# Experts and closing stage joined in one block, with norm statistics behind the expert tiles and loops written out

## The edit

The closing block is gone; its work is appended to each engine's program in the expert block. The steps over expert tiles are written out in Python instead of a hardware loop, and the expert numbers of ten tiles are packed in two words of three bits per tile, read once per eight tiles and unpacked by shift and mask. The norm statistics of head pair i (16 in all) run behind expert tiles 4i to 4i+4: the squares on ScalarE, then sum, guard and two half reciprocals on VectorE. The roots are taken after the experts, all in four instructions. The eight chunks have a buffer each for expert rows, in the room of the expert weights, and for residual rows, which are loaded during the expert tiles. `On` and `OnT` and the PSUM banks of the closing stage are doubled. The residual rows are added by GpSimd instead of VectorE.

```diff
+    words = in_block.rearrange("p i (w n) -> p (i w) n", n=PER_WORD)
+    then(nc.vector.tensor_tensor(words, words, place_of..., ALU.mult))
+    then(nc.vector.tensor_reduce(word_sums, words, AX.X, ALU.add))
+    nc.vector.tensor_copy(expert_words[:, :, 0:2], word_sums...)
...
     def load(i):
-        eng.load(registers, expert_rows[0:1, bass.ds(i, 1), :]...)
-        return [bass.RuntimeValue.of_register_unchecked(r, min_val=0, max_val=E - 1) for r in registers]
+        eng.load(registers, expert_words[0:1, bass.ds(i, 1), 0:2]...)
+        words = [bass.RuntimeValue.of_register_unchecked(r, ...) for r in registers]
+        return [((words[n // PER_WORD] >> EXPERT_BITS * (n % PER_WORD)) & (E - 1)
+                 ).with_bounds(min_val=0, max_val=E - 1) for n in range(BLOCK + 2)]
...
     step(0, 0, load(0))
-    with eng.Fori(0, NIT3 - 2) as it:
-        e = load(it)
-        step(it, 1, e)
-        step(it, 2, e)
-    e = load(NIT3 - 2)
-    for n in (1, 2, 3, 4):
-        step(NIT3 - 2, n, e)
+    last = SLOT_TILES // BLOCK - 1
+    for j in range(last + 1):
+        e = load(j)
+        for n in range(1, BLOCK + 1):
+            step(j * (BLOCK // 2), n, e)
...
+    # SyncE
+    for c in range(NCH):
+        sp.wait_ge(y_ready, seen(4 * c + 1, 0))
+        sp.dma_start(xr[c][:], x_v[c]).then_inc(xr_loaded, 16)
+    for u in range(2):
+        sp.wait_ge(y_stored[u], 16 * (NIT3 + 1))
+    for c in range(NCH):
+        for k in range(TOP_K):
+            sp.dma_start(yg[c][:, :, k, :], y_v[k, c]).then_inc(y_loaded[c], 16)
+    for c in range(NCH):
+        sp.wait_ge(res_ready, c + 1)
+        sp.dma_start(out_v[c], xr[c][:]).then_inc(stored, 16)
...
+    # GpSimd, behind the last scatter
+    pool.wait_ge(xr_loaded, 16 * NCH)
+    for c in range(NCH):
+        pool.wait_ge(gated, c + 1)
+        nc.gpsimd.tensor_tensor(xr[c][:], yg[c][:, :, 1, :], xr[c][:], ALU.add).then_inc(res_ready, 1)
...
+    # TensorE, behind the last tile
+    turn_norms(0)
+    turn_norms(1)
+    for c in range(NCH):
+        project(c)
+        if c + 2 < NCH:
+            turn_norms(c + 2)
...
     # ScalarE
         act_out(it, n)
+        squares(2 * it + n)      # every 4th tile: Square of VO[:, i], 128x512
...
+    act.wait_ge(inverted, 2 * NIT)
+    for b in range(B):
+        nc.scalar.activation(of, of, ACT.Sqrt, scale=gain ** 2).then_inc(norm_ready, 1)
+    nc.scalar.activation(silu_table[:], ident[:, 0:1], ACT.Silu)
+    turned_out(0)
+    turned_out(1)
+    for c in range(NCH):
+        first_expert(c)
+        out_curve(c)
+        if c + 2 < NCH:
+            turned_out(c + 2)
...
     # VectorE
         output(it, n - 1, e)
+        norms(2 * it + n)
...
+        if part == 0:
+            nc.vector.tensor_reduce(norm[:, i, :], sq[:].rearrange("p (a c) -> p a c", c=GROUP), AX.X, ALU.add)
+        if part == 1:
+            nc.vector.scalar_tensor_tensor(out=per_head, in0=d1e[:, i]..., scalar=GROUP * RMS_EPS, in1=per_head, ...)
+        if part >= 2:
+            half = norm[:, i, (part - 2) * NORMS // 2:(part - 1) * NORMS // 2]
+            nc.vector.reciprocal(half, half).then_inc(inverted, 1)
...
+    normalise(0)
+    normalise(1)
+    for c in range(NCH):
+        second_expert(c)
+        if c + 2 < NCH:
+            normalise(c + 2)
+        finish(c)
```

More of the change, by code:

```diff
@@ L39 @@
 KB_UNIT = 4
+BLOCK = 8
+PER_WORD = (BLOCK + 2) // 2
+EXPERT_BITS = 3
 def credited(it, per, event):
@@ L110 @@
 SORT_ITS = T // P * TOP_K // NP
+NORM_TILES = 4
+NORMS = QT * 2 * DH // GROUP
 SORT_AT = {1: (0, 1), 2: (2,), 3: (3, 4), 4: (5,), 5: (6, 7)}
@@ L181, in build @@
         rcmp = routing(SLOT_TILES * (E + 1))
-        expert_rows = sb("expert_rows", [P, SLOT_TILES // 2, 4], I32)
+        place_of = routing(PER_WORD)
+        word_sums = routing(SLOT_TILES // BLOCK * 2)
+        in_block = routing(SLOT_TILES // BLOCK * (BLOCK + 2)).rearrange("p (i n) -> p i n", n=BLOCK + 2)
+        expert_words = sb("expert_words", [P, SLOT_TILES // BLOCK, 4], I32)
         Qs_first = sb("Qs_first", [P, 2, S], F32R)
@@ L311, in _ @@
                                             ).then_inc(consts_done, 1)
+                    for n in range(PER_WORD):
+                        nc.gpsimd.memset(place_of[:, n:n + 1], float(1 << EXPERT_BITS * n)).then_inc(consts_done, 1)
                     nc.gpsimd.tensor_copy(count_f, count_i[:]).then_inc(const_step, 1)
@@ L493, in _ @@
                     low_weights(1)
-                    dve.wait_ge(consts_done, 6)
+                    dve.wait_ge(consts_done, 6 + PER_WORD)
                     dve.wait_ge(w_loaded, 80)
@@ L547, in _ @@
                     then(nc.vector.tensor_reduce(rcmp[:, SLOT_TILES * E:], cs, AX.X, ALU.add))
[L548 to L552, removed]
+                    of_tile = rcmp[:, SLOT_TILES * E:].rearrange("p (i n) -> p i n", n=BLOCK)
+                    NR = SLOT_TILES // BLOCK
+                    nc.vector.tensor_scalar(in_block[:, :, 0:BLOCK], of_tile, float(E - 1), None, ALU.min)
+                    nc.vector.tensor_scalar(in_block[:, 0:NR - 1, BLOCK:], of_tile[:, 1:, 0:2], float(E - 1), None,
+                                            ALU.min)
+                    then(nc.vector.memset(in_block[:, NR - 1:NR, BLOCK:], 0.0))
+                    words = in_block.rearrange("p i (w n) -> p (i w) n", n=PER_WORD)
+                    then(nc.vector.tensor_tensor(words, words, place_of.unsqueeze(1).broadcast_to(
+                        [P, 2 * NR, PER_WORD]), ALU.mult))
+                    then(nc.vector.tensor_reduce(word_sums, words, AX.X, ALU.add))
+                    nc.vector.tensor_copy(expert_words[:, :, 0:2], word_sums.rearrange("p (i w) -> p i w", w=2))
                     dve.wait_ge(odds_ready, 1)
@@ L646, in _ @@
                         pe.sem_inc(parts_stored[i], 16)
-                    pe.wait_ge(consts_done, 6)
+                    pe.wait_ge(consts_done, 6 + PER_WORD)
                     def turn_rows(b, h):
@@ L1243, in build @@
             ys = [sb(f"ys{u}", [P, D], where=ph) for u in range(2)]
+            norm = sb("norm", [P, NIT, NORMS], where=ph)
+            sq = sb("sq", [P, QT * 2 * DH], where=ph)
+            d1e = sb("d1e", [P, NIT, QT, 2], where=ph)
+            xr = [sb(f"xr{c}", [P, CT, D], where=ph) for c in range(NCH)]
+            On = [sb(f"On{u}", [P, CT, D], where=ph) for u in range(2)]
+            OnT = [sb(f"OnT{u}", [P, CT, HC, P], where=ph) for u in range(2)]
+            silu_table = sb("silu_table", [P, 1], where=ph)
+            words = CT * TOP_K * D
+            gub_room = gub_sb[:].rearrange("p e n -> p (e n)")
+            dn_room = dn_sb[:].rearrange("p c e n -> p (c e n)")
+            gu_room = gu_sb[:].rearrange("p c e n -> p (c e n)")
+            room = [gub_room[:, n * words:(n + 1) * words] for n in range(2)]
+            room += [dn_room[:, n * words:(n + 1) * words] for n in range(2)]
+            room += [gu_room[:, n * words:(n + 1) * words] for n in range(4)]
+            yg = [r.rearrange("p (t k d) -> p t k d", t=CT, k=TOP_K) for r in room]
+            HT = CT // 2
+            gain = math.sqrt(GROUP) * (1.0 - L_INIT)
             xs_turned = sem("xs_turned")
@@ L1257, in build @@
             y_stored = [sem(f"y_stored{u}") for u in range(2)]
+            squared = sem("squared")
+            summed = sem("summed")
+            d1_squared = sem("d1_squared")
+            guarded = sem("guarded")
+            inverted = sem("inverted")
+            norm_ready = sem("norm_ready")
+            xr_loaded = sem("xr_loaded")
+            y_loaded = [sem(f"y_loaded{c}") for c in range(NCH)]
+            on_ready = sem("on_ready")
+            on_turned = sem("on_turned")
+            onT_ready = sem("onT_ready")
+            att_bank = sem("att_bank")
+            ff_half = sem("ff_half")
+            ff_ready = sem("ff_ready")
+            ft_ready = sem("ft_ready")
+            gated = sem("gated")
+            res_ready = sem("res_ready")
+            stored = sem("stored")
             hbank = [bank[0][:, 0:CH], bank[0][:, CH:]]
@@ L1262, in build @@
             ybank = [bank6, bank7]
+            tbank = [[bank[2][:, 0:CH], bank[2][:, CH:]], [bank6[:, 0:CH], bank7[:, 0:CH]]]
+            wbank = [[bank[i][:, 0:CH], bank[i][:, CH:]] for i in range(2)]
             NIT3 = SLOT_TILES // 2
@@ L1269, in build, with _ @@
             with nc.Block(no_gpsimd_drain=True) as block:
+                @block.sync
+                def _(sp):
+                    x_v = x.rearrange("(c t p) d -> c p t d", c=NCH, p=P)
+                    out_v = out.rearrange("(c t p) d -> c p t d", c=NCH, p=P)
+                    y_v = y_dram[0:TOP_K * T, :].rearrange("(k c t p) d -> k c p t d", k=TOP_K, c=NCH, p=P)
+                    for c in range(NCH):
[9 more added lines that the diff above has]
+                        sp.dma_start(out_v[c], xr[c][:]).then_inc(stored, 16)
+                    sp.wait_ge(stored, 16 * NCH)
                 @block.gpsimd
```

(138 more changed lines are left out.)

210 lines of the change are left out of this document (removed).

## What the kernel has to compute

```python
xn = _layernorm(x)
# attention: 8 heads, two softmax maps for each, causal
attn = attn[:, :nh] - attn[:, nh:] * lmbda
out = attn @ v
o = out.reshape(b, nh, s, nh, dv // nh)                    # groups of 4 numbers
o = o * rsqrt(mean(o * o, axis=-1) + EPS) * (1.0 - L_INIT)
s = o.transpose(...).reshape(b, s, nh * dv) @ wo.T
# experts: 8 of them, the best 2 for each token
gate_up = h @ gate_up_proj + bias;  act = (up + 1) * gate * sigmoid(1.702 * gate)
ff = sum over the 2 experts of score * (act @ down_proj + bias)
out = x + s * silu(ff)
```

## Where the time went without the edit

| | |
|---|---|
| median of 3 runs | 1067.05 us (1066.12 to 1068.31) |
| the profiled execution: its time, its span | 1073.48 us, 1071.8 us |
| busy share PE, DVE, ACT, POOL | 86%, 84%, 72%, 27% |
| first to last gate matmuls of the 72 tiles | from 746.5 us, to 969.5 us |
| closing stage: first load issued, last residual rows added | 978.3 us, 1068.2 us |
| 880 to 960 us: PE, DVE, ACT busy, granted clock | 79.31, 54.39, 27.38 us, 1.00 |
| 984 to 1060 us: PE, DVE, ACT busy, granted clock | 43.92, 66.88, 60.39 us, 0.81 |
| per chunk: sum of squares, reciprocal (DVE) | 1.22 us, 1.75 us |
| per chunk: one table load (two each), Silu, one of two copies of `OnT` (ACT) | 1.28 us, 1.06 us, 0.59 us |

### One profiled run, no edit

The page is one execution under the profiler, slowest core; times in us unless marked ns, Lnnn a source line. Parts: engine busy times, 40 slices in busy tenths (PEclk is TensorE's granted clock), DMA queues, the critical chain, the costliest instruction groups (busy, mean ns, idle before and its releaser), DMA issues. The chain is left out here.

```text
span 1071.8 us, 24970 instructions
## 1 busy us (share of the span) xinstructions
PE 923.8 (86%) x6626; PEld 649.8 (61%) x6627; DVE 904.7 (84%) x1777; ACT 773.2 (72%) x1983; POOL 285.8 (27%) x478
## 2 busy tenths in 40 slices
PE   4999967898989898989898989897999999993765
PEld 3877755666666666666666666664566566562543
DVE  6777867999999999999999999994666666665887
ACT  3544446999999999999999999996333333333874
POOL 3000001333333323332000010012566666662000
PEclk9999996999999999999999999998999999997788
DMA  6988975757675767576865656431222222225364
GB/s 214 338 292 284 305 292 113 151 130 176 156 160 124 169 161 166 120 162 124 114 128 107 131 103 135 100 79 30 69 83 88 83 83 88 78 83 173 127 219 137
DMA packets 89629, 157.52 MB, mean 147 GB/s; under 512 B 19612, under 2 KB 48796, under 8 KB 89564
## 3 DMA queue, kind: packets, MB, share of 16 engines
q1 hardware_dynamic: 80544, 137.52, 50.6%
q0 software_dynamic: 9056, 19.67, 5.9%
HBM read 104.66 MB, written 52.49 MB: 147 GB/s over the span
## 5 line engine op out<-in xcount | busy, mean ns | idle before, releaser
L1147 DVE TENSOR_REDUCE nmax<-bank 128x1 f32<-128x1024 f32 (+3 forms) x256 | 260.3, 1017 | 6.6 <-PE bank L979 6.6
L1080 ACT ACTIVATE Pr_long<-bank,nmax 128x1024 f32<-128x1024 f32 (+3 forms) x256 | 252.5, 986 | 9.9 <-DVE nmax L1147 9.8
L1107 ACT COPY AT<-bank 128x512 f32<-128x512 f32 (+3 forms) x384 | 177.5, 494 | 3.6 <-PE bank L1018 1.8
L977 PE MATMUL bank<-Ks_first,Qs_first 128*128 128x512 f32 (+3 forms) x384 | 123.7, 412 | 29.3 <-ACT Pr_short L1094 20.3
L1094 ACT ACTIVATE Pr_short<-bank,nmax 128x128 f32<-128x128 f32 (+3 forms) x256 | 138.7, 542 | 9.2 <-DVE nmax L1165 1.7
L1018 PE MATMUL bank<-ident,Pr_long 128*128 128x128 f32 x832 | 127.6, 280 | 18.4 <-DVE Pr_long L1197 18.2
L850 POOL COPY VO<-Ob 128x64 f32 (+1 forms) x128 | 30.4, 238 | 414.5 <-ACT Ob L1116 414.1
L1350 PE MATMUL bank<-gu_sb,xsT 128*128 x288 | 139.7, 609 | 1.2 <-DVE hid L1453 0.5
L1197 DVE SCALAR_TENSOR_TENSOR Pr_long<-Pr_long,coef 128x1024 f32<-128x1024 f32 (+3 forms) x128 | 137.6, 1075 | 0.0
L977 PE MATMUL bank<-Ks_second,Qs_second 128*128 128x512 f32 (+3 forms) x384 | 119.6, 400 | 20.1 <-ACT Pr_short L1094 17.8
L979 PE MATMUL bank<-maskb,identb 128*128 128x128 bf16 x512 | 117.7, 233 | 0.0
(11 more groups left out here) (161 smaller groups left out, 1676.4 us busy)
## 6 DMA issues: line engine op xcount, KB each, us to landing
q_parts<-PARTS SPq DMA_DIRECT2D x32, 512.0 KB, 3.5
k_parts<-PARTS SPq DMA_DIRECT2D x32, 512.0 KB, 4.4
Qs_first<-q_parts SPq DMA_DIRECT2D x64, 256.0 KB
Ks_first<-k_parts SPq DMA_DIRECT2D x64, 256.0 KB
Qs_second<-q_parts SPq DMA_DIRECT2D x64, 256.0 KB
Ks_second<-k_parts SPq DMA_DIRECT2D x64, 256.0 KB
yg<-y_dram SPq DMA_DIRECT2D x16, 512.0 KB, 5.2
X<-x SPq DMA_DIRECT2D x8, 512.0 KB, 6.0
```

The source lines that it names most:

```text
L977: nc.tensor.matmul(at[:, c0:c1], Qs[head][:, m, q * P:(q + 1) * P], Ks[head][:, m, c0:c1], start=True, stop=(c1 < N))
L1080: nc.scalar.activation(long_probs(p)[:, m, 0:N], long_slot[m][:, 0:N], ACT.Exp, bias=nmax[:, 4 * p + m:4 * p + m + 1], scale=1.0, accum_ou ...
L1107: nc.scalar.copy(AT[u % 6][:, 0:w], tb[u % BANKS][:, 0:w]).then_inc(unit_out, 1)
L1147: nc.vector.tensor_reduce(nmax[:, 4 * p + m:4 * p + m + 1], long_slot[m][:, 0:N], AX.X, ALU.max, negate=True).then_inc(long_maxed, 1)
```

## Expected

TensorE bounds the expert tiles, a relay of single engines the closing stage. From the first load near 984 us, the closing terms end near 1042 of 1071.8 us: 30 us less, 27 with the allowance; predicted 1040 us, range 1028 to 1055.

## Timing with the edit

New time over old: 0.9739, so faster.

The changed kernel took 1038.78 us (median; 1037.28 to 1041.5) against 1066.84 us for the kernel before (four executions each), a ratio of 0.9739 with a 95% interval of 0.9726 to 0.9753. That is 28 us, or 2.6%, less.

The account below looks back on a forecast made before the run.

Parts of the forecast that it names:

- TensorE bounds the tiles and VectorE has slack: Expert tiles: gate matmuls 3.02 us apart; statistics of 1.8 us per four tiles fit VectorE's 2.7 us of waiting.
- the allowance: Expert tiles: 3 us in all for norm statistics and register work of the packed expert numbers.
- the rival, tiles stretched to 3.4 us and the gain given back: Expert tiles: register arithmetic and statistics stretch 3.02 us to over 3.4, giving back 28 us; slower had chance 0.05.
- A chunk costs 6.9 us instead of about 10.5: Closing stage: experts 1.70 and 1.67, normalising 1.43, half a turning 0.6, copies 1.18, handovers 0.3 us.
- The loads of the expert rows cost 5 to 6 us every second chunk: Closing stage: loads of expert rows waited for buffers, 5 to 6 us every second chunk; this wait goes.
- The table loads are part of the cost: Closing stage: two table loads of 1.28 us each leave every chunk, along with the statistics.
- The end of the stage: Closing stage: six chunks 41.4 us, two short ones 9.0, last gating 1.4, GpSimd's addition 3.0, store and end 3.5.
- the short end: Closing stage's last two chunks: 9.0 us together, each from first expert 1.70, second expert 1.67 and Silu 1.06.

## Review

### Why the prediction was right, and which of its steps were not

The main cause: the norm statistics left a closing stage in which the engines wait for each other in turn, and went behind expert tiles in which VectorE had time to spare. With the statistics alone put back per chunk the changed kernel took 1062.7 us instead of 1038.8: 23.9 of the 28 us. In the tiles no cost of them shows: the 72 tiles took 223.0 to 223.8 us in four traces with them and 223.1 to 223.5 us in three without. Some 6 us more came from the new order of the closing stage, and the written-out loops gave nothing. The statistics were only taken back in the new order; what moving them would give in the old one was not measured.

**TensorE bounds the tiles and VectorE has slack: right.** The prediction said that the statistics fit into VectorE's waits for TensorE. Tiles stayed 3.02 us apart with 32.6 us of statistics added on VectorE. Past the first tile it waited 37 us for the gate matmuls with them and 60 us without. One head pair took 2.0 us of VectorE where the prediction estimated 1.8. The prediction allowed 3 us for the statistics and the register work together. The statistics showed no cost, and written-out loops with packed numbers, alone in the kernel before, made it 1.2 us longer (ratio 1.0014, 1.0001 to 1.0028). So the allowance was larger than what came, and the rival, tiles stretched to 3.4 us and the gain given back, did not happen.

**A chunk costs 6.9 us instead of about 10.5: right for the new chunk, too high for the old.** From the first chunk to the seventh the changed kernel took 6.70 us a chunk: 7.3 us for the first, then 6.5 to 6.8. The kernel before had 9.8 us from first to last, so the old period was 0.7 us too high in the prediction. The new one, which carried the sum, was built from durations of single operations and the order in which they wait for each other.

**The loads of the expert rows cost 5 to 6 us every second chunk: wrong.** With the old load order put back alone the kernel took 1038.68 us, the same as changed, and with load order and statistics back 1063.08 us, the same as the statistics alone. In the first of these traces the load order did cost 1.8 us, a wait of 2.05 us before the last first expert, and a shorter end of the stage hid it: the late chunk no longer met GpSimd's addition, which saved 1.9 us. Its price is about 2 us in all, not 5 to 6 in every second chunk. The step misread the chain of waits of the kernel before. There "DMA yg<-y_dram" stood with 5.1 to 6.5 us before four of the eight first experts, and the prediction took that for its price. But a chain shows only the path that came last, not by how much: in the same trace ScalarE sat idle for those loads 7.3 us in all, 4.2 of them for the very first one, which nothing hides. What is left is 3.1 us. The sum was not hurt, since it counted the new chunk from its own operations and never subtracted this item.

**The table loads are part of the cost: right in kind, small in size.** The prediction listed two table loads of 1.28 us among what each chunk loses. Put back alone, 20.5 us of ScalarE's time, they cost 3.6 us. Where the second expert kept its length, a chunk was not longer with them (within 0.03 us), because ScalarE would have waited for VectorE then; the time went where the later gating made GpSimd's addition meet the second expert. With all statistics back, the root was ready when VectorE's second expert ended, and a chunk was 3.1 us longer. By that timeline the chain pays for the reciprocal of 1.75 us between second expert and normalising and the squares of 1.07 us before the next first expert; neither was tried alone. Every table load in these traces showed 1283 ns in the mean, and with the loads put back the next activation began 0.01 to 0.02 us behind a load, and a load 0.01 us behind the activation before it. The section "What ACT_TABLE_LOAD costs" of the Trainium skill's page "ScalarE: Activation LUTs" gives about 1283 ns for the load, which agrees, and about 1380 ns of drain for every switch, which does not show here.

**The end of the stage: right sum, by luck in part.** The prediction had 41.4 us for six chunks, 9.0 for two short ones, 1.4 for the last gating, 3.0 for GpSimd's addition, 3.5 for the rest. Measured: 40.2 us for six chunks, 4.4 for the seventh, 5.3 to the end of the last second expert, 2.4 for Silu and gating, 2.3 for the addition and 3.5 to the end. That is 58.1 us against 58.3. The six chunks were 1.2 us shorter than counted, and the addition was 0.7 us shorter than four times the GpSimd operation of 128x256 from which it was estimated. The last second expert was 1.9 us longer than counted: GpSimd's addition for the seventh chunk started 0.23 us ahead of it, and one VectorE operation of 0.48 us took 2.39 us and ended 0.28 us behind GpSimd's. With the addition on VectorE the same four operations took 1.66 us, and the kernel 1036.45 us. That agrees with the section "SBUF: two separate sides" of the Trainium skill's page "SBUF — State Buffer", by which VectorE and GpSimd hold a shared pair of ports one at a time, for a whole instruction, when VectorE has two inputs in SBUF and GpSimd reads there too. In the other chunks of the changed kernel at most the last 0.14 us of the addition met VectorE's work, so the hold showed once. The longer second expert and the two shorter terms cancelled, which nothing in the prediction had secured.

**Not foreseen: 6 us from the closing stage's shape.** With the statistics per chunk as before, but the joined block, doubled buffers and a lead of two chunks kept, the kernel took 1062.7 us, and with the old closing stage behind the same written-out tiles 1068.8 us. In the traces the last chunk's first expert stood 20.0 us before the end in the old shape and 13.6 us in the new, where its projection is long done. Up to the seventh chunk both took the same 58.8 us. The eighth came 4.4 us behind the seventh in the new shape and 9.7 us in the old, because its normalising and turning were done ahead. Against that the first chunk started 5.5 us later, as two chunks' statistics came before it. So the gain lies in the last two chunks, as a lead of two chunks would give it, but which of the rearrangements gives the 6 us was not tried one by one. GpSimd's addition is no part of it: with the addition on VectorE the kernel was 2.3 us faster. The prediction priced the short end from the new order and so had this in its total without naming it.

### What to carry to other kernels

Where a stage is a relay between engines, write down one period as the chain of single operations; only work that stands in that chain pays, and here moving it into the slack of a stage bound by TensorE paid in full. Table loads or DMAs seen in the chain are not thereby worth their length: the idle time that they cause on the waiting engine is the better bound, and a run with the old wait put back tests it. Read that run's trace too: an unchanged time can be two effects of 2 us that cancel. Before giving VectorE's work to GpSimd, look at what VectorE will do in those microseconds, above all at the end of the kernel.

### What was unexpected of the hardware

- A 128x1024 float32 addition took GpSimd 2.34 us and VectorE 1.22 us, and a two-input VectorE operation that met GpSimd's took 2.39 us instead of 0.48. In the kernel with the table loads put back alone it happened in five chunks, seen as second experts of 1.86, 2.35, 2.50, 2.54 and 3.58 us instead of 1.67.
- After 5.8 us without work TensorE turned the third chunk at a granted clock of 0.50, its level of 1.2 GHz, in 1.97 us; the next chunk, behind a projection of 4.79 us and a wait of 0.74 us, was turned at 1.00, the level of 2.4 GHz, in 1.10 us. In the changed kernel's closing stage (stretch and its us, busy us of PE, PEld, DVE, ACT and POOL, granted clock, DMA share, GB/s):

```profile
986.40:988.30 1.90, 1.90 (x9) 1.90 (x10) 1.13 (x2) 0.59 (x1) 0.59 (x1) 0.50 1.10 348
...
993.70:994.80 1.10, 1.10 (x9) 1.10 (x10) 1.10 (x2) 0.36 (x1) 0.00 (x0) 1.00 1.10 350
```
